# Weight quarters built from raw weights loaded a second time, and an earlier place for the second sequence's columns

**Trace summary.** How to read it: one execution, slowest core, us unless ns; L and a number is a source line. 1 busy time by engine, 2 the same in 40 slices (tenths; PEclk the granted TensorE clock), 3 DMA queues, 4 the chain that set the end, 5 groups by cost and what they waited for, 6 DMA issues and landing times.

```text
span 831.0 us, 11671 instructions
## 1 busy us (share of the span) xinstructions
PE 815.5 (98%) x3598; PEld 669.5 (81%) x3598; DVE 592.2 (71%) x1084; ACT 318.7 (38%) x599; POOL 160.4 (19%) x170
## 2 busy tenths in 40 slices
PE   7999899999999999999999999999999999999998
PEld 4788678888888888888888888888888888888886
DVE  7898997856776676866859568694686856777423
ACT  3576341433424334433324334243341533424332
POOL 5369031200121020300204002130021200121000
PEclk9999899999999999999999999999999999999999
DMA  8587914466136541365332652426514465124511
GB/s 282 178 307 226 365 66 152 124 174 172 51 114 179 151 149 55 117 190 167 101 126 76 189 166 74 151 76 189 168 46 151 117 174 174 44 72 127 141 37 50
DMA packets 64438, 117.85 MB, mean 142 GB/s; under 512 B 8096, under 2 KB 8224, under 8 KB 64416
## 3 DMA queue, kind: packets, MB, share of 16 engines
q1 hardware_dynamic: 64416, 117.58, 45.1%
HBM read 100.74 MB, written 16.81 MB: 141 GB/s over the span
## 4 chain that ended last, share of the span: by engine, by line
PE 92%; DVE 6%; DMA 1%; issue 1%; SPq 0%; ACT 0%; DVEq 0%; ACTq 0%
PE bank L1259 14%; PE bank L1260 14%; PE bank L1273 13%; PE bank L1274 13%; PE bank L1144 7%; PE bank L1145 7%; PE bank L1146 7%; PE bank L1199 5%; PE bank L1200 5%; PE bank L1201 5%; DVE win_lo L800 1%; PE bank L1281 1%; DMA xz<-in_x_cols 1%; DVE xz L782 1%; DVE res L956 0%
## 5 line engine op out<-in xcount | busy, mean ns | idle before, releaser
L1259 PE MATMUL bank<-zt_hi,up_ring 128*128 128x512 f32 x512 | 200.2, 391 | 0.0
L1260 PE MATMUL bank<-zt_lo,up_ring 128*128 128x512 f32 x512 | 199.4, 389 | 0.0
L1273 PE MATMUL bank<-down_ring,hid_hi 128*128 128x512 f32 x480 | 188.4, 393 | 4.1 <-DVE hid_lo L947 4.1
L1274 PE MATMUL bank<-down_ring,hid_lo 128*128 128x512 f32 x480 | 188.0, 392 | 0.0
L947 DVE TENSOR_TENSOR hid_lo<-full,hid_hi 128x512 fp32r<-128x512 f32 x128 | 94.9, 746 | 119.4 <-ACT hid_hi L625 119.4
L624 ACT ACTIVATE full<-bank,uscale_c 128x512 f32<-128x512 f32 x128 | 88.1, 688 | 229.9 <-PE bank L1260 229.3
L1259 PEld LDWEIGHTS bank<-zt_hi,up_ring 128*128 128x128 f32 x512 | 96.1, 188 | 19.8
L1260 PEld LDWEIGHTS bank<-zt_lo,up_ring 128*128 128x128 f32 x512 | 96.1, 188 | 19.8
L1273 PEld LDWEIGHTS bank<-down_ring,hid_hi 128*128 128x128 f32 x480 | 90.6, 189 | 25.4 <-DVE hid_lo L947 6.0
L1274 PEld LDWEIGHTS bank<-down_ring,hid_lo 128*128 128x128 f32 x480 | 90.8, 189 | 18.6
L611 ACT ACTIVATE junk<-kvb 128x512 bf16<-128x512 f32 x64 | 40.4, 631 | 162.4 <-DVE kvb L822 156.6
(11 more groups left out here) (166 smaller groups left out, 1347.6 us busy)
## 6 DMA issues: line engine op xcount, KB each, us to landing
up_ring<-sign_store SPq DMA_DIRECT2D x112, 256.0 KB, 2.6
down_ring<-sign_store SPq DMA_DIRECT2D x112, 256.0 KB, 2.6
res<-in_x SPq DMA_DIRECT2D x8, 1024.0 KB, 7.2
out<-res SPq DMA_DIRECT2D x32, 256.0 KB, 2.0
xz<-in_x_cols SPq DMA_DIRECT2D x6, 1024.0 KB, 5.5
xz<-in_up SPq DMA_DIRECT2D x16, 256.0 KB, 4.2
xz<-in_down SPq DMA_DIRECT2D x16, 256.0 KB, 4.6
sign_store<-up_ring SPq DMA_DIRECT2D x16, 256.0 KB, 4.8
```

Of the source, the lines that this page charges most:

```text
L1259: mm(bank[:], sign[:, k, :], zt_hi[:, k, :], start=(k == 0), stop=False)
L1260: last = mm(bank[:], sign[:, k, :], zt_lo[:, k, :], start=False, stop=(k == K - 1))
L1273: mm(banks[r][:], hid_hi[:, c % HID_SLOTS, s], sign, start=(c == 0), stop=False)
L1274: last = mm(banks[r][:], hid_lo[:, c % HID_SLOTS, s], sign, start=False, stop=(c == H - 1))
```

**Starting point.**

| what | value |
|---|---|
| median of 3 runs | 832.91 us (832.45 to 834.14) |
| profiled execution: time, span | 832.83 us, 831.0 us |
| PE busy | 815.5 us (98%) |
| DVE busy | 592.2 us (71%) |
| ACT busy | 318.7 us (38%) |
| POOL busy | 160.4 us (19%) |
| chain that ended last | PE 92%, DVE 6%, DMA 1%, issue 1% |
| idle of PE put down to `hid_lo` on DVE, line L947 | 4.1 us |
| issue to landing, `xz<-in_up`, `xz<-in_down` | 4.2 us, 4.6 us (median) |
| clock granted to PE, in 40 slices | 9 tenths or more in all |

**Task.**

```python
xn = layernorm(x)
# attention: Xn = layernorm(xn) * gamma + beta
Q, K, V = split(Xn @ W_in + b_in, 3)             # 512 x 512 weights each
K, V = rotary(K), rotary(V)
A = 0.5 * sum_over_rows(cos_sim(K) * cos_sim(V)) + 0.5
att = (A * Q) @ W_out + b_out + xn
# feed-forward, 2048 hidden features
ffn = relu(xn @ sign(up).T * up_scale) @ sign(down).T * down_scale * output_scale
out = x + att + ffn
```

**Modification.** Before, VectorE rebuilt the four whole weights of a half by adding their high and low parts (`weight_part`), then formed four differences (`weight_quarter`). Now the raw quarters are loaded from DRAM again (eight loads of 256 KB), ScalarE scales one of them by gamma (`scaled_value`, once for each half), and VectorE forms each quarter with one multiply-and-add, gamma or minus gamma as the scalar. High and low parts of the quarters are formed in earlier chunks. In the SP queue, the loads of the next sequence's columns come ahead of four stores of down signs (chunks 4 to 7), which are spread behind the column loads.

```diff
+            def raw_quarter(half, i):
+                if half:
+                    sp.wait_ge(t_lo_set, i + 1)
+                elif i == 3:
+                    sp.wait_ge(acc_set, 1)
+                src = (w_in[0, half], w_in[1, half], w_in[1, 2 + half], w_in[0, 2 + half])[i]
+                sp.dma_start(sums[i], src).then_inc(t_raw_in[i], 16)
...
             keep_up(1)
+            for i in range(3):
+                raw_quarter(0, i)
             for c in range(RING, H):
                 up_raw(c)
...
+                if c == 2 * RING - 1:
+                    raw_quarter(0, 3)
                 if c == 2 * RING:
                     load_rows(0)
+                if KEEP <= c:
+                    raw_quarter(1, c - KEEP)
...
                     spread_scales()
-                    for c in range(RING, 2 * RING):
-                        keep_down(c)
                     sp.wait_ge(up_signed, H)
                     for k in range(K):
                         if k:
                             sp.wait_ge(down_signed, KEEP + k + 1)
                         sp.dma_start(xz[:, k, :], x_cols[1, k]).then_inc(x1_in[k], 16)
                         if k:
-                            keep_down(2 * RING + k - 1)
+                            keep_down(RING + 2 * k - 2)
+                            keep_down(RING + 2 * k - 1)
+                    keep_down(KEEP - 2)
...
+            def scaled_value(half):
+                act.wait_ge(t_raw_in[1], 16 * (half + 1))
+                nc.scalar.activation(sums[1], sums[1], ACT.Copy,
+                                     scale=gamma_c[:, half:half + 1]).then_inc(value_scaled, 1)
...
                             sign_down(1)
+                        if n == 3:
+                            scaled_value(0)
...
-                    if first and 5 <= c < 9:
-                        weights_hi(0, c - 5)
-                    if first and 13 <= c < 15:
-                        weights_hi(1, 2 * (c - 13))
-                        weights_hi(1, 2 * (c - 13) + 1)
+                    if first and 3 <= c < 7:
+                        weights_hi(0, c - 3)
+                    if first and c == 8:
+                        scaled_value(1)
+                    if first and 10 <= c < 12:
+                        weights_hi(1, 2 * (c - 10))
+                        weights_hi(1, 2 * (c - 10) + 1)
                     if not last and c == (8 if first else 9):
                         roots(b + 3, slice(0, R))
...
-            def weight_part(half, i):
-                if half:
-                    dve.wait_ge(t_lo_set, 4)
-                else:
-                    dve.wait_ge(acc_set, 1)
-                slot = (K_TOP, V_TOP, V_LOW, K_LOW)[i]
-                step(nc.vector.tensor_tensor(sums[i], win_hi[:, slot, half, :].bitcast(F32),
-                                             win_lo[:, slot, half, :].bitcast(F32), ALU.add))
-
-            def weight_quarter(base, half, i):
-                landed(base, count[0])
-                if i >= 2:
+            def weight_quarter(half, i):
+                raw, other, out = ((0, 1, 0), (2, 1, 1), (2, 0, 2), (3, 2, 3))[i]
+                if i == 0:
+                    dve.wait_ge(minus_gamma_set, 1)
+                    dve.wait_ge(value_scaled, half + 1)
                 else:
                     dve.wait_ge(t_set, half * 4 + i)
-                out, less = ((0, 0), (1, 1), (2, 0), (3, 2))[i]
-                whole = (1, 2, 2, 3)[i]
-                nc.vector.tensor_tensor(sums[out], sums[whole], sums[less], ALU.subtract).then_inc(t_set, 1)
+                dve.wait_ge(t_raw_in[raw], 16 * (half + 1))
+                gain = minus_gamma[:, half:half + 1] if i == 0 else gamma_c[:, 2 + half:3 + half]
+                nc.vector.scalar_tensor_tensor(out=sums[out], in0=sums[raw], scalar=gain, in1=sums[other],
+                                               op0=ALU.mult, op1=ALU.add if i == 0 else ALU.subtract
+                                               ).then_inc(t_set, 1)
...
-                    if first and c == 2:
-                        weight_part(0, 0)
-                    if first and c == 3:
-                        weight_part(0, 1)
-                        weight_part(0, 2)
-                    if first and c == 4:
-                        weight_part(0, 3)
-                        weight_quarter(base, 0, 0)
-                    if first and 5 <= c < 8:
-                        weight_quarter(base, 0, c - 4)
+                    if first and 2 <= c < 4:
+                        weight_quarter(0, 2 * (c - 2))
+                        weight_quarter(0, 2 * (c - 2) + 1)
+                    if first and 4 <= c < 8:
+                        weights_lo(0, c - 4)
                     if first and 9 <= c < 11:
-                        weights_lo(0, 2 * (c - 9))
-                        weights_lo(0, 2 * (c - 9) + 1)
-                    if first and c == 10:
-                        weight_part(1, 0)
+                        weight_quarter(1, 2 * (c - 9))
+                        weight_quarter(1, 2 * (c - 9) + 1)
                     if first and c == 11:
-                        weight_part(1, 1)
-                        weight_part(1, 2)
-                        weight_part(1, 3)
+                        weights_lo(1, 0)
+                        weights_lo(1, 1)
                     if first and 12 <= c < 14:
-                        weight_quarter(base, 1, 2 * (c - 12))
-                        weight_quarter(base, 1, 2 * (c - 12) + 1)
-                    if first and 14 <= c:
-                        weights_lo(1, 2 * (c - 14))
-                        weights_lo(1, 2 * (c - 14) + 1)
+                        weights_lo(1, c - 10)
```

More of the change, by code:

```diff
@@ L114, in attention_ffn_kernel @@
         beta_c = sb("beta_c", [P, K])
+        minus_gamma = sb("minus_gamma", [P, 2])
         bq_c = sb("bq_c", [P, K])
@@ L246, in attention_ffn_kernel @@
         sz_set = sem("sz_set")
+        t_raw_in = [sem(f"t_raw_in{i}") for i in range(4)]
+        value_scaled = sem("value_scaled")
+        minus_gamma_set = sem("minus_gamma_set")
         t_set = sem("t_set")
@@ L1118, in _ @@
                 piece(n)
+            nc.vector.tensor_scalar(minus_gamma[:], gamma_c[:, 0:2], -1.0, None, ALU.mult).then_inc(minus_gamma_set, 1)
             first_stats((2, 3))
```

**Effect.** Run time stayed within half a per cent, down by 0.17%.

The changed kernel took 831.9 us (median of 20 runs, 830.92 to 833.91); the kernel before took 833.62 us in the same comparison (20 runs). The ratio is 0.9983 with a 95% interval of 0.9976 to 0.9989: faster by 0.17%, some 1.4 us (the medians differ by 1.7). The profiled execution took 831.92 us (832.83 before), its span is 830.1 us (831.0). That of the kernel before is 0.8 us faster than its median of 20 runs, so the two profiles show 0.9 us of the gain.

A forecast was written before the change was run, and what follows sets the result against it. PE, busy 98% of the span, was taken to bound the kernel, except where it waits for VectorE's chain; six operations leaving that chain gave 832.9 - 3.9 = 829.0 us, range 826.2 to 832.0.

The forecast's parts named there:

- What bounds the stage is VectorE's chain from the columns' landing to the last low part of the queries: VectorE runs unbroken from 90.20 to 121.7 us; PE's output projection hangs on that end, so the gain is what VectorE loses.
- The wait of ScalarE in chunk 8, until about 74 us: ScalarE waits for the second half's value quarter, loaded behind raw down signs issued at 68.71 us, some 4.5 us to landing.
- This wait only eats what moving four stores behind the column loads gives, so the columns stay near 85.33 us: In the SP queue, ScalarE's delay uses up the time won by moving four stores; column loads stay near 85.33 us.
- The square root of the next row scales, the scales' store and their reload all follow later: Behind ScalarE's wait in chunk 8, these three steps ahead of the column loads come later; no separate size given.
- Six operations, 3.9 us, leave the chain: Behind 90.20 us VectorE loses two differences and four low parts; a pair of low parts takes 1.29 us, six about 3.9.
- The sum: 3.9 us from VectorE's work, with PE's shorter stalls and regained clock inside that: 832.9 - 3.9 = 829.0 us.
- The extra 2 MB lie mostly outside the saturated stretch: The added loads of raw quarters were to fall mostly outside the saturated stretch; no time was put on them.
- The clock comes back inside the sum: PE's granted clock, fallen to 0.50 around 92 to 104 us, recovers; this adds nothing beyond the 3.9 us.

**Why the prediction was right in direction and wrong in size.**

The prediction gave 829.0 us, 3.9 us faster; measured were 831.9 us, a ratio of 0.9983, some 1.4 us faster.

The main cause of the small gain is one wait. ScalarE needs the second half's value quarter in hidden chunk 8, but its load was issued only 5 us earlier, and ScalarE stood still for 3.72 us. With nothing changed but this scaling moved one chunk later, the kernel took 829.6 us instead of 831.9, ratio 0.9951: some 4.1 us faster than before. The prediction had counted on this wait, though, and set it against the gain of the new order. What it had wrong is the size of its one term, the work that leaves VectorE's chain (2.85 us instead of 3.9), and that this chain would begin when it did (it began 1.89 us later).

- *What bounds the stage is VectorE's chain from the columns' landing to the last low part of the queries.* Right. In the profile before, it ended at 121.68 us, after the change at 120.72, with the scaling later at 117.83; the spans followed: 831.0, 830.1, 827.2 us, each 709.3 or 709.4 us more than that end.
- *The wait of ScalarE in chunk 8, until about 74 us.* Foreseen; it lasted until 75.05.
- *This wait only eats what moving four stores behind the column loads gives, so the columns stay near 85.33 us.* This step failed: the columns were issued at 86.72 us, and VectorE began on them at 92.09 instead of 90.20. But the wait is the smaller part of it. It held the store of the row scales back by 2.72 us, and the new order brought the columns 2.46 us nearer to that store; that is 0.26 us net, close to what was forecast. Another 0.50 us is the columns' landing (5.37 us from their issue to VectorE's first operation, before 4.87). The largest part, 1.13 us, stands in the profile before any of this, as VectorE came to its first bias at 25.88 instead of 24.75 us; the prediction put it at nothing. Where ScalarE did not wait, such a later start reached the store nearly in full: the store came 53.48 us behind the first bias in the kernel before, 53.48 with the new order alone, 53.49 with the scaling moved, and 53.74 with that and minus gamma moved.
- *The square root of the next row scales, the scales' store and their reload all follow later.* They did, but another path set how late. The sign of the next up chunk also stands behind the wait in ScalarE's order (76.92 us, before 71.47), the SP queue waits for that sign with 4.9 us of nothing issued, and only behind the raw signs comes the store of the row scales (82.08, before 78.23). With the square root alone put ahead of the wait, the row scales lay ready for 5.6 us before SP came to their store, instead of 2.9: the queue carried the delay.
- *Six operations, 3.9 us, leave the chain.* This is the term that was mis-sized: 2.85 us. Two differences and three of the four low parts left the chain; the fourth stands behind the first columns, at 95.47 us. So it is five operations of some 0.6 us, not six of 0.65.
- *The sum.* The forecast of 3.9 us, less 1.05 for the mis-sized term, 1.13 for the later start, 0.26 for what the wait cost beyond the order's gain and 0.50 for the landing, makes 0.96 us; the profiles' spans differ by 0.9 us. The new order of loads and stores alone, with the old weight work, gave a ratio of 0.9983, as much as the whole change. So the new way to form the weights brought next to nothing as it stood, and some 0.3% (0.9983 to 0.9951) once its scaling did not wait. This goes by difference: the new weights with the old order were not run.
- *The extra 2 MB lie mostly outside the saturated stretch.* Right of the stretch from 92 to 104 us: the last of these loads is issued at 78.89 us. They do fill another, with a DMA share of 1.05 from 72 to 76 us (0.90 before). It is not their bytes that count: with the second half's loads cut to a quarter of them, ScalarE waited 3.81 us instead of 3.72, and the time was 831.4 us.
- *The clock comes back inside the sum.* Right. It stayed at 1.00 where it had fallen to 0.50, yet the new order alone, with the clock still falling to 0.50, has a span of 830.2 us against 830.1. PE stood idle for 1.25 us from 116 to 120 us instead, before the low parts of the queries.

That a load takes over 4 us to its use even with 64 KB (issued at 70.34, used at 74.41 us) is what makes a load just ahead of its use dear. The Trainium skill, in "DMA: Bandwidth & Descriptors", section "Anatomy of one DMA — SWDGE (gpsimd) path", puts a fixed cost of about 2.0 us on a transfer through GpSimd, mostly for its completion, whatever its size. The trace agrees that most of the time doesn't go with size; for the loads of the SP queue in this stretch it shows about twice that figure (4.07 us for 64 KB, 5.00 for 256 KB), and the measurement decides. It is not so everywhere in this kernel. The page of the changed kernel has a median of 2.6 us from issue to landing for the 256 KB loads of signs that the later sequences make:

```profile
up_ring<-sign_store SPq DMA_DIRECT2D x112, 256.0 KB, 2.6
```

So the 4 to 5 us belong to a stretch in which the DMA engines' share is 1.05 (72 to 76 us, while ScalarE waits). How much of them is waiting behind other transfers was not tested.

What stays open is where the later start comes from. In the profile of the changed kernel it is not the small operation that writes minus gamma: VectorE was 1.06 us late when it came to that operation, and with the operation moved out of the start the first bias came at 25.80 us, against 25.72 to 26.07 us in the kernels that have it there. Two kernels that are the same up to the row statistics began these at 19.46 and 18.25 us, so the start varies by 1.2 us without a change to it, as much as is to be explained. There is one profile of each kernel; whether the change lengthens the start on the average, and so how much of the 1.13 us is in the medians, was not settled.

**What to carry to other kernels.**

When an engine that works in order gets a new operation that waits for a load, look at what stands behind it in its order, and at which queue waits for that, until you come to a transfer that the critical engine needs; that sum, not the wait's own length or that engine's busy share (ScalarE: 38%), is its price. A load should be issued at least its time to landing ahead of its use, and that time is to be read from the stretch where the load will run: here 4 to 5 us even when it is small, in later sequences 2.6; where that can't be had, move the use, not the load. When a change has two parts, cost each alone: here one part brought the measured gain, and the other paid for itself only after one line had moved. When two profiles differ at some point, look how far back the difference reaches before you put it down to what stands just ahead: 1.13 of the 1.89 us here were there already at 25 us.

**What the runs showed of the hardware.**

The granted clock didn't follow the sum of PE's idle time. In the kernel before, PE idled for 0.73 + 1.88 = 2.6 us from 92 to 100 us, and the clock began to fall there, to 0.50 from 100 us on; with the square root ahead of the scaling, the same windows have more idle time and no fall:

```profile
92.00:96.00 4.00, 2.94 (x13) 2.08 (x12) 1.94 (x2) 0.62 (x2) 0.00 (x0) 1.00 1.01 373
96.00:100.00 4.00, 2.11 (x8) 1.42 (x8) 3.93 (x6) 1.27 (x2) 0.00 (x0) 1.00 1.05 402
```

PE idles for 1.06 + 1.89 = 2.95 us at 1.00, the upper of its two levels (2.4 GHz). With the new order alone it idled less, 0.84 + 1.17 = 2.0 us from 92 to 100 us, and the clock fell to 0.50, the lower one (1.2 GHz). The runs don't show what makes the difference.

VectorE's operations take longer beside GpSimd's. The addition of the output bias to a row (128x512, two operands in SBUF) took 1.67 us at 104.75 us, while GpSimd formed its row sums, and 0.69 us at 111.75, when GpSimd had ended:

```profile
104.75 1.67 DVE L980 TENSOR_TENSOR res<-res,bout_bc 128x512 f32<-128x512 f32 x1
...
111.75 0.69 DVE L980 TENSOR_TENSOR res<-res,bout_bc 128x512 f32<-128x512 f32 x1
```

The Trainium skill, in "SBUF — State Buffer", section "Who interferes with whom", has it that a VectorE instruction with two inputs in SBUF contends with a GpSimd instruction that reads SBUF; the trace agrees, with 1.67 against 0.69 us. The transfers are not the reason: VectorE's low part at 95.47 us, also with two operands in SBUF, took 0.68 us at a DMA share of 1.05 with no GpSimd work beside it.
